# The patch embedding in two PSUM banks, with its row table earlier

## The diff under test

Three things: the row table's product moves from behind chunk 3 to behind chunk 1, ahead of the wait for the second transfer; each product is split into two of 128 columns, which accumulate in two banks (1 and 2) instead of one; and VectorE takes the statistics of each half as that half is complete, then joins them. The transfers are the same three; `TOK_LOADS` only gets another form.

```diff
-TOK_LOADS = 3
-ROWS_AFTER = 3
+TOK_LOADS = (0, 2, 4, 6)
+ROWS_AFTER = 1
...
-        stats0 = sb("stats0", [P, 6])
+        stats0 = sb("stats0", [P, EC, 6])
...
+        h0 = [psum[0:T, 1 + j, 0:P] for j in range(EC)]
...
-            o = bank[2][0:T, 0:E]
             for c in range(PC):
-                if c % (PC // TOK_LOADS) == 0:
-                    pe.wait_ge(d_embed[c * TOK_LOADS // PC], 16)
-                last = mm(o, patches_sb[:, c, :], tok_w_sb[:, c, :], start=(c == 0), stop=(c == PC - 1))
+                if c in TOK_LOADS:
+                    pe.wait_ge(d_embed[TOK_LOADS.index(c)], 16)
+                for j in range(EC):
+                    last = mm(h0[j], patches_sb[:, c, :], tok_w_sb[:, c, j * P:(j + 1) * P], start=(c == 0), stop=(c == PC - 1))
+                    if c == PC - 1:
+                        last.then_inc(ev["proj_done"], 1)
                 if c == ROWS_AFTER:
                     pe.wait_ge(d_rows, 16)
-                    mm(o, sel_sb[:, :], rows_sb[:, :], start=False, stop=False)
-            last.then_inc(ev["proj_done"], 1)
+                    for j in range(EC):
+                        mm(h0[j], sel_sb[:, :], rows_sb[:, j * P:(j + 1) * P], start=False, stop=False)
...
-            wait("proj_done")
-            h0 = bank[2][0:T, 0:E]
-            step(nc.vector.bn_stats(stats0[0:T, :], h0))
-            step(nc.vector.bn_aggr(mean0[0:T, :], stats0[0:T, :]))
+            for j in range(EC):
+                wait("proj_done", j + 1)
+                last = nc.vector.bn_stats(stats0[0:T, j, :], h0[j])
+            step(last)
+            step(nc.vector.bn_aggr(mean0[0:T, :], stats0[0:T, :, :].rearrange("p j s -> p (j s)")))
             for c in range(EC):
                 f = slice(c * P, (c + 1) * P)
-                ts(hc0[0:T, f], h0[:, f], mean0[0:T, 0:1], None, ALU.subtract).then_inc(ev["hc0_ready"], 1)
+                ts(hc0[0:T, f], h0[c], mean0[0:T, 0:1], None, ALU.subtract).then_inc(ev["hc0_ready"], 1)
```

More of the change, by code:

```diff
@@ L220, in tower_kernel @@
             sem(n) for n in ("d_rows", "d_const", "d_w0", "d_l1", "d_small", "d_b1", "d_wo2", "d_gamma", "d_out"))
-        d_embed = [sem(f"d_embed{i}") for i in range(TOK_LOADS)]
+        d_embed = [sem(f"d_embed{i}") for i in range(len(TOK_LOADS) - 1)]
         d_qkv = [sem(f"d_qkv{i}") for i in range(3)]
@@ L263, in _ @@
         def _(sp):
-            for i in range(TOK_LOADS):
-                c = slice(i * PC // TOK_LOADS, (i + 1) * PC // TOK_LOADS)
+            for i in range(len(TOK_LOADS) - 1):
+                c = slice(TOK_LOADS[i], TOK_LOADS[i + 1])
                 sp.dma_start(embed_sb[:, c], embed[:, c]).then_inc(d_embed[i], 16)
```

## The computation

```python
def _L0_tok_ref(x, W, b, cls_token, pos_embed):
    ...
    proj = jnp.einsum('bnd,ed->bne', patches, W) + b
    cls = jnp.broadcast_to(cls_token, (B, 1, cls_token.shape[-1]))
    return jnp.concatenate([cls, proj], axis=1) + pos_embed

h = _L0_tok_ref(x, W, b, cls_token, pos_embed)
h = jnp.concatenate([jnp.broadcast_to(cls_tok, (h.shape[0], 1, h.shape[2])), h], axis=1)
h = h + _L0_attn_ref(_layernorm(h), ...)          # _layernorm: (x - mean) / sqrt(var + 1e-5)
h = h + _L0_ffn_ref(_layernorm(h), ...)
h = h + _L1_attn_ref(_layernorm(h), ...)
h = h + _L1_ffn_ref(_layernorm(h), ...)
```

## Baseline

| | |
|---|---|
| median of 3 runs (lowest to highest) | 63.19 us (62.67 to 63.24) |
| the profiled execution's own time | 62.95 us |
| its span, slowest core (all cores) | 61.2 us (60.6 to 61.2) |
| mean granted TensorE clock of the cores | 0.987 to 1.000 |
| TensorE busy | 54.7 us (89%) |
| VectorE busy | 27.2 us (44%) |
| chain that ended last, by engine | PE 67%, DVE 14%, DMA 10% |
| statistics of the row, 76x256 (L801) | 1 of 429 ns |
| statistics in halves, 76x128, at the kernel's end (L1008) | 2, mean 295 ns |

### One profiled run, no edit

How to read it: one execution, slowest core, us unless ns; L and a number is a source line. 1 busy time by engine, 2 the same in 40 slices (tenths; PEclk the granted TensorE clock), 3 DMA queues, 4 the chain that set the end, 5 groups by cost and what they waited for, 6 DMA issues and landing times.

```text
span 61.2 us, 1222 instructions; the slowest of 8 cores (60.6 to 61.2 us)
## 1 busy us (share of the span) xinstructions
PE 54.7 (89%) x466; PEld 46.7 (76%) x466; DVE 27.2 (44%) x96; ACT 22.6 (37%) x64; POOL 12.7 (21%) x37
## 2 busy tenths in 40 slices
PE   4999699799999799999999999999999999999400
PEld 2776347589896677889878869999999999999300
DVE  1000004949969624166979743689511511000650
ACT  2600000469179463337918233902610110132900
POOL 6920008539308960000004000300000000000000
PEclk9999999999999999999999999999999999999999
DMA  0799799999889999999851000000000000000001
GB/s 0 202 265 214 247 310 348 351 283 274 257 297 332 321 370 370 354 305 354 305 220 50 0 0 0 0 0 0 11 0 0 0 0 0 0 0 0 0 0 54
DMA packets 2549, 9.32 MB, mean 152 GB/s; under 512 B 452, under 2 KB 880, under 8 KB 1776
## 3 DMA queue, kind: packets, MB, share of 16 engines
q1 hardware_dynamic: 2480, 9.19, 47.2%
q10 hardware_dynamic: 64, 0.06, 0.3%
HBM read 9.17 MB, written 0.08 MB: 151 GB/s over the span
## 4 chain that ended last, share of the span: by engine, by line
PE 67%; DVE 14%; DMA 10%; ACT 2%; issue 2%; SPq 1%; DVEq 0%; ACTq 0%
PE psum L609 20%; DMA embed_sb<-in_embed 10%; PE psum L309 8%; PE psum L576 5%; PE psum L300 4%; PE psum L340 3%; PE psum L550 3%; PE psum L463 3%; PE psum L318 3%; PE psum L405 3%; DVE prod L834 2%; DVE psum L836 2%; PE psum L325 2%; PE psum L360 2%; PE psum L505 1%
## 5 line engine op out<-in xcount | busy, mean ns | idle before, releaser
L609 PE MATMUL psum<-wide,w_sb 128*128 128x128 f32 (+1 forms) x112 | 14.6, 270 | 0.0
L609 PEld LDWEIGHTS psum<-wide,w_sb 128*128 128x128 f32 x112 | 14.0, 192 | 0.0
L300 PE MATMUL psum<-still 128*128 128x256 bf16 x50 | 8.9, 332 | 0.9 <-POOL still L1041 0.9
L300 PEld LDWEIGHTS psum<-still 128*128 128x128 bf16 x50 | 5.8, 121 | 2.5 <-POOL still L1041 0.9
L576 PE MATMUL psum<-wo_sb,wide 128*76 128x128 f32 x32 | 5.9, 274 | 0.0
L801 DVE BATCH_NORM_STATS2 stats<-psum 76x6 f32<-76x256 f32 x1 | 0.4, 429 | 8.9 <-PE psum L340 8.9
L340 PE MATMUL psum<-embed_sb 128*76 128x256 f32 x12 | 3.8, 445 | 0.5 <-DMA embed_sb<-in_embed 0.5
L755 ACT ACTIVATE wide<-up_b 128x76 f32<-128x76 f32 x6 | 1.5, 263 | 7.0 <-DVE up_b L984 7.0
L984 DVE TENSOR_TENSOR up_b<-psum,b_tok 128x76 f32<-128x76 f32 x5 | 1.2, 237 | 6.4 <-PE psum L609 6.1
L666 ACT ACTIVATE hc0T<-psum 128x76 f32<-128x76 f32 x2 | 0.4, 234 | 8.9 <-PE psum L351 8.9
L309 PE MATMUL psum<-wide,wl_sb 128*128 128x128 f32 x24 | 3.6, 284 | 0.0
(11 more groups left out here) (198 smaller groups left out, 101.3 us busy)
## 6 DMA issues: line engine op xcount, KB each, us to landing
w_sb<-in_w SPq DMA_DIRECT2D x4, 1024.0 KB, 19.6
wl_sb<-in_wl SPq DMA_DIRECT2D x1, 1024.0 KB, 10.8
wo_sb<-in_wo SPq DMA_DIRECT2D x1, 1024.0 KB, 15.5
embed_sb<-in_embed SPq DMA_DIRECT2D x3, 332.0 KB, 6.0
wqkv_sb<-in_wqkv SPq DMA_DIRECT2D x3, 256.0 KB, 5.4
w_sb<-in_w SPq DMA_DIRECT2D x1, 640.0 KB, 7.4
const_sb<-in_const SPq DMA_DIRECT2D x1, 217.5 KB, 5.3
out<-y SPq DMA_DIRECT2D x1, 80.0 KB, 1.7
```

The source lines that it names most:

```text
L300: mm(o, still[:, :].to_broadcast([P, P]), still[:, :].to_broadcast([P, WARM]), start=not started, stop=not started, skip_group_check=True)
L609: last = mm(o[:, 0:n], w1_sb[:, f, c * NX + e, :], xm[:, e, c, 0:n], start=(k == 0), stop=(k == NX * EC - 1), skip_group_check=True)
```

## Timing with the edit

New time over old: 0.9942, so faster.

The changed kernel takes 62.74 us (median of 22 runs, 62.29 to 63.3) against 63.13 us for the kernel before in the same comparison; the ratio is 0.9942, with a 95% interval of 0.9915 to 0.9969. That is 0.37 us of 63.13, forecast as some 0.3. The ratios and the mean spans further down leave out runs in which the cores of a die were over 1% longer at a lower clock, or which lie over 1.5% above the fastest of their kernel.

What follows compares the result with a forecast made beforehand. Bound first by the embedding's transfers, then TensorE: the row table ends at 6.75 + 0.2 + 0.58 = 7.5 us, 2.11 us of products end at 9.6 instead of 9.89, saving some 0.3 us: 62.8 us, between 62.4 and 63.2.

Steps and rivals of the forecast that it cites:

- The row table leaves the stretch behind the second third and fills idle time: TensorE, embedding product: row table's 0.58 us moves behind the first third, where 0.46 us is idle; some 0.3 us saved.
- Twice as many weight loads cost 0.1 to 0.3 us in the first third: First third, TensorE perhaps at its lower level: eight loads instead of four may add 0.1 to 0.3 us.
- The warming matmuls set when the transposes start, so the statistics add nothing: After the product: ten warming matmuls hold TensorE 1.12 us, longer than the statistics need; halved statistics add nothing.
- From the second third's landing TensorE runs without a gap: Embedding product: after the second third lands at about 7.2 us, TensorE runs unbroken; products end at 9.6 instead of 9.89.
- Behind the transposes no transfer ends a wait, and the saving reaches the end: Rest of the kernel: the path is serial, so the some 0.3 us saved should reach the end.
- The way to a slower kernel that was named, 0.6 us of work past the landing: First third with slow doubled loads, and row table, run 0.6 us past the landing: about 63.5 us; slower by over 1%: 0.10.
- the 7.2 us that the prediction used for the landing: Second third of the embedding's transfers: lands at about 7.2 us, ending TensorE's idle 0.46 us.

## Afterwards

### Why the prediction was right in time and wrong in three of its steps

The prediction was 62.8 us, some 0.3 us less than before; measured were 62.74 us against 63.13, ratio 0.9942 (0.9915 to 0.9969). The main cause of the gain is the earlier row table: moved alone it gave 0.9946 (0.9915 to 0.9976), while the split into two banks with halved statistics, alone, gave 0.9991 (0.9963 to 1.0019).

- **The row table leaves the stretch behind the second third and fills idle time: right, but mis-sized.** It was priced at the 0.58 us that it has on the chain of waits. On core 3 the stretch from the second third's landing to the end of the product fell from 2.52 to 1.81 us. With the row table alone moved, eight records follow each other without a break in 1.78 us, so in their midst it had cost 0.74 us. The row of an operation on the chain leaves out what its neighbours lose on its account.
- **Twice as many weight loads cost 0.1 to 0.3 us in the first third: wrong, they cost nothing.** While TensorE was slow, records of 128 columns followed each other every 0.21 us and records of 256 every 0.43. On core 7 of the changed kernel the eight records of the first third took 1.70 us; four of 256 at 0.43 take as long. The loads hid behind the matmuls there as they did later.
- **The warming matmuls set when the transposes start, so the statistics add nothing: wrong.** VectorE sets it. From the first warming matmul to the transposes it was 1.37 us before, 1.26 to 1.27 us after, and 1.45 to 1.46 us with both halves awaited before the statistics start, each on every core. The rows that the prediction gave for it hold no statistics. The sign was there in the chain of waits of the kernel before, behind the warming matmuls that begin at 9.89 us and take 1.12:

```profile
11.01 0.09 issue
11.10 0.27 PE psum L351
```

The weight load of the transposes stood idle 0.34 us, also put down to "issue". The chain had picked the engine's own previous work, and "issue" hid the wait. The gain is 0.11 us, less than the comparisons of whole kernels can tell apart; the mean span of all cores shows 0.1 us for the split alone.

- **From the second third's landing TensorE runs without a gap: true before, missed for the changed kernel.** In the profile of the changed kernel, with TensorE earlier, two of eight cores waited 0.72 and 0.76 us for the last third. With that wait taken away, and chunks 4 and 5 multiplied from the data of 0 and 1, the ratio is 0.9889 (0.9851 to 0.9927): on the slowest core some 0.3 us more would have been saved. The landings were in the profile of before (the slowest of the three transfers took 5.8 to 6.6 us over its cores), and they were not set against the earlier need. By them alone the wait would have been short, though: if the last transfer starts at 1.65 us, as on core 0 of the changed kernel, and takes 6.6, it lands at 8.25 us, and core 6, where the 6.6 us stand, began its second third at 7.04 us, took 1.09 and would have been ready at about 8.13 us (an estimate). An earlier need is not the whole cause either: with the split alone and the row table in its old place, one core waited 0.74 us for its last third. Whether the kernel before meets such late landings in other executions stays open.
- **Behind the transposes no transfer ends a wait, and the saving reaches the end: right in the two profiles, nearly.** From the transposes to the end every core took 50.0 to 50.2 us before and 50.1 after; the 50.2 is a core whose chain runs over a transfer of weights needed later. In the profiles of the four kernels run to find the cause it was five cores of 32, with 50.3 to 50.6 us, three of them in the kernel without the wait for the last third. So part of what is saved ahead can be lost to the next transfer.

The errors lie on both sides: the row table's larger price and the statistics' 0.11 us for the change, the last third's wait against it. That the sum came out near is partly luck. The way to a slower kernel that was named, 0.6 us of work past the landing, made no core slower: the two cores that start their transposes later than before are the two that waited for the last third. Where TensorE was latest, on core 7, the row table ran from 6.84 to 7.42 us, 0.2 us past the 7.2 us that the prediction used for the landing, and the transposes still began at 10.49 us instead of 10.93.

### What to carry to other kernels

Price the removal of an operation by the stretch it stands in, with and without it, and not by its own row. When work is moved ahead of a wait, ask when the next transfer lands, on all cores, since the time is that of the slowest: in the changed kernel's profile the two slowest cores were the two whose last transfer came late. Where the chain shows a short "issue" between an engine's own work and an instruction that has a semaphore, look at when the producer ended: the wait may be there.

### What the runs showed of the hardware

The same three transfers of one kernel land at quite different times on the eight cores. The slowest of the three took 5.7 to 7.3 us from issue to landing over the cores of the changed kernel, 5.8 to 7.7 over those of the kernel with the row table alone moved, 5.7 to 7.6 with the split alone, and 5.8 to 6.6 over those of the kernel before, one execution each. The rows of the embedding's tile on core 0 of the changed kernel, duration in ns and landing in us (before, on another core, the slowest matmul took 634 ns and the slowest load 250; here the slow level was over when the first third came):

```profile
L341 PEld LDWEIGHTS psum<-embed_sb x24: 143/147/149, 4.3 to 9.7; 128*76 128x76 f32 x24
L341 PE MATMUL psum<-embed_sb x24: 271/273/333, 4.4 to 9.8; 128*76 128x128 f32 x24
DMA to landing us min/median/max: 3.2/6.0/7.3
```

The third number of the last line is the late last third. Why one core's is late in an execution and not in the next was not tried.

TensorE does not leave its slow level at the same time on all cores. In the changed kernel the first third took 0.96 us on core 0 and 1.70 us on core 7, in one execution, behind the same warming matmuls, which run from 0.89 us. The granted clock reads 1.00 over core 0's stretch and read 1.00 over the slow one of the kernel before as well; the spacing of the records, 0.21 us against 0.11, is what shows the factor of two. The Trainium skill, "TensorE: Matmul & The Clock Gate", section "What's actually happening", tells of two levels, 1.2 and 2.4 GHz, with the lower one as the default from which activity releases the engine. The trace agrees with the factor and with the order, slow first.
